# Layers one and two of a recommendation tower, cut into four strips of 32 columns and placed between the small matmuls of the per-sample products

## The chip, the cores and the metric

The kernel runs on one core of a Trainium2 chip. The metric is the device time in microseconds (us) of one execution. The engines named below are TensorE (PE for its matmuls, PEld for its weight loads), VectorE (DVE), ScalarE (ACT), GpSimd (POOL) and SyncE (SP, which only issues transfers here).

## The reference, cut to what matters

2048 samples, 26 tables of 128 columns, float32 throughout.

```python
all_emb = concatenate([bottom[:, None, :], e], axis=1)        # 2048 x 27 x 128, e = 26 gathered rows
gram = einsum('bfd,bgd->bfg', all_emb, all_emb)               # per sample 27 x 27 products
z = gram[:, TRIU_I, TRIU_J]                                   # the 351 pairs above the diagonal
h = concatenate([z, bottom], axis=1)                          # 2048 x 479
h = maximum(h @ W_top1 + b_top1, 0)                           # 479 -> 512  (layer one)
h = maximum(h @ W_top2 + b_top2, 0)                           # 512 -> 256  (layer two)
y = h @ W_top3                                                # 256 -> 1
```

## The kernel before, in words

**Tiles and chunks.** The samples are worked through in 16 tiles t of 128. Two tiles make a chunk c (chunk c holds tiles 2c and 2c+1, for c from 0 to 6); tiles 14 and 15 are chunks 7 and 8. The order of work is a list, `STEPS`, written by `first_window`, `window(t)` and `last_windows`; every engine walks the same list and does its own part of each step, in order. The steps are:

- `turn`: TensorE transposes four gathered embedding columns (L604, 4 matmuls); ScalarE copies the result into `embT` (L502).
- `pick p`: a small table is looked up by a matmul with one-hot columns. VectorE builds the one-hot columns one pick ahead (L432); TensorE multiplies them with the table's high and low part (L588 and L589, 20 or 16 matmuls of 256 to 512 columns) and then spreads the indices of a later pick (L561); ScalarE copies the result into `hotT` (L494).
- `gram t u` (u is 0 or 1, a *gram unit* below): TensorE computes the 27 x 27 products of 64 samples, one matmul per sample, each of 32 weight columns and 27 moving columns, in the four 32-column strips of the array in turn (L621). ScalarE copies unit 0 out of PSUM and VectorE unit 1 (L367).
- `hidden1 c y` (y is 0 or 1): half of layer one of chunk c, 8 matmuls of 128 weight columns and 256 moving columns (L638 on the bottom output, L642 on `zT`). ScalarE copies y = 0 and VectorE y = 1 into `h1T`. `hidden2 c`: layer two, 8 matmuls (L657), copied into `h2T` by VectorE. `y c`: the last layer, 8 matmuls in 32-column strips (L670), copied by ScalarE.

The profile counts a float32 matmul as two records, so a gram unit is 128 records and half of layer one is 16.

**The way through memory.** After `gram` unit 1 of a chunk's second tile, SyncE writes the chunk's products to `scratch` in DRAM (`write_products`, L278, four transfers, which wait for both copies of the last tile) and reads the pairs back, regrouped, into `zT` (`read_pairs`, L287, three transfers, which wait for all the writes). The semaphore `z_in` says that they have landed. `hidden1 c 0` is the first step that needs them: its first matmul works on the bottom output, and the wait stands ahead of the second.

**Other orders.** Before `gram t 0` TensorE waits for `emb_staged`, ScalarE's copies of tile t into `embT` (`stage(t)`, L518 and L520, which ScalarE starts when `gram t-1 1` is done), and for the copy of the tile's last turn. The three PSUM banks of `workP` go round over the steps gram, hidden1, hidden2 and y. GpSimd issues the 272 gathers (L361) in one stream and may be ten turns ahead of TensorE.

By *window t* this document means the stretch from the last gram unit of tile t-1 to the last gram unit of tile t, and by *mark* its beginning: the start of the first TensorE record after that unit.

## Time and profile before

| what | us |
|---|---|
| median of 3 runs | 385.23 (383.45 to 387.29) |
| span of the profiled execution | 382.8 |
| PE busy | 344.8 (90%) |
| POOL busy | 260.8 (68%), to about 346 |
| DVE busy | 225.6 (59%) |
| ACT busy | 133.2 (35%) |

The span is the time from the first to the last instruction of the profiled execution. A busy TensorE means that some matmul was under way, not that the array was at its peak: a record lasts longer than the distance to the next one's start, so the rate is read from the distance of starts. In a row on a stretch of time, the stretch is followed by its length, the busy times of PE, PEld, DVE, ACT and POOL with their numbers of instructions in brackets, the granted TensorE clock (1.00 is 2.4 GHz, 0.50 is 1.2 GHz), the busy share of the DMA engines and GB/s. In a row of a timeline, the start is followed by the length, up to the end of the last instruction of the row.

### The profile page before, as it was taken

The page shows a single profiled execution, that of the slowest core. Times are in us where ns is not written, and L with a number is a line of the kernel's source. Part 1 is how long each engine was busy: PE and PEld are TensorE (multiplying, and loading weights), DVE is VectorE, ACT ScalarE, POOL GpSimd, SP SyncE. Part 2 cuts the span into 40 slices and gives each one's busy share as a digit, 9 for nine tenths or more (in the row PEclk, how much of TensorE's full clock was granted, in tenths as well). Part 3 has the DMA queues.
Part 4 walks back from the last instruction along what each step waited for, and adds up shares of the span by engine and source line. Part 5 has one row for each costly group of instructions (what it writes and reads, how often), then busy time and mean ns, then how long its engine had stood idle before and what let it go on. Part 6 is the DMA issues. An engine that isn't in the chain of part 4 may idle for free.

```text
span 382.8 us, 12761 instructions
## 1 busy us (share of the span) xinstructions
PE 344.8 (90%) x5800; PEld 296.7 (78%) x5800; DVE 225.6 (59%) x181; ACT 133.2 (35%) x237; POOL 260.8 (68%) x280
## 2 busy tenths in 40 slices
PE   0677799899999999999999999999999989987975
PEld 0666687678887878878888877889888979876865
DVE  4799399999466655669666383647535705410121
ACT  2762453342251425124152334205252435155000
POOL 6777778777777777777777777777777777770000
PEclk9999899999999999999999999999999999999999
DMA  7966214456222532226322362225322632264130
GB/s 211 240 186 137 56 50 109 130 167 159 61 60 67 129 98 57 63 58 136 92 59 69 77 151 59 62 57 123 107 59 69 134 97 68 54 139 96 34 53 2
DMA packets 44602, 36.71 MB, mean 96 GB/s; under 512 B 33324, under 2 KB 38390, under 8 KB 44548
## 3 DMA queue, kind: packets, MB, share of 16 engines
q1 hardware_dynamic: 34169, 17.79, 19.7%
q0 software_dynamic: 8704, 17.84, 17.8%
q8 instruction: 46, 0.75, 0.8%
q10 hardware_dynamic: 1675, 0.26, 0.4%
q14 instruction: 8, 0.07, 0.1%
HBM read 29.67 MB, written 6.20 MB: 94 GB/s over the span
## 4 chain that ended last, share of the span: by engine, by line
PE 78%; DVE 8%; DMA 5%; issue 4%; ACT 3%; SPq 1%; ACTq 1%; DVEq 0%
PE featP L588 18%; PE featP L589 17%; PE workP L621 14%; PE workP L642 10%; PE workP L657 7%; PE featP L604 7%; DVE onehot L432 5%; PE workP L638 4%; DVE hot_lo L447 3%; PE idsP L561 2%; DMA embT<-table 2%; DMA scratch<-gram 1%; DMA w_sb<-table 1%; DMA zT<-scratch 1%; PE workP L670 1%
## 5 line engine op out<-in xcount | busy, mean ns | idle before, releaser
L361 POOL DMA_INDIRECT rows<-table,idx_all x272 | 259.9, 956 | 84.1 <-issue 81.1
L432 DVE TENSOR_TENSOR onehot<-idsP,rowid 125x1536 fp32r<-125x1536 f32 (+4 forms) x115 | 188.2, 1689 | 26.8 <-PE featP L589 25.8
L588 PE MATMUL featP<-onehot,hot_hi 125*128 125x512 f32 (+2 forms) x406 | 145.1, 366 | 15.3 <-DVE hot_lo L447 7.6
L589 PE MATMUL featP<-onehot,hot_lo 125*128 125x512 f32 (+2 forms) x406 | 140.7, 355 | 0.0
L588 PEld LDWEIGHTS featP<-onehot,hot_hi 125*128 125x128 f32 x406 | 78.4, 193 | 25.9 <-DVE hot_lo L447 7.9
L589 PEld LDWEIGHTS featP<-onehot,hot_lo 125*128 125x128 f32 x406 | 78.5, 193 | 7.5
L621 PEld LDWEIGHTS workP<-embT 128*32 128x32 f32 x4096 | 46.0, 110 | 25.9 <-issue 23.2
L621 PE MATMUL workP<-embT 128*32 128x27 f32 x4096 | 55.6, 196 | 11.3 <-issue 6.0
L494 ACT COPY hotT<-featP 128x512 f32<-128x512 f32 (+3 forms) x49 | 22.7, 473 | 96.5 <-PE featP L589 96.5
L642 PE MATMUL workP<-zT,w_sb 126*128 126x256 f32 (+1 forms) x216 | 47.7, 356 | 0.7 <-DMA zT<-scratch 0.7
L518 ACT COPY embT<-hotT 128x512 f32<-128x512 f32 (+1 forms) x44 | 35.7, 877 | 32.6 <-PE workP L621 25.4
L502 ACT COPY embT<-featP 128x512 f32<-128x512 f32 x68 | 38.2, 595 | 21.7 <-PE featP L604 21.2
L367 DVE COPY gram<-workP 128x432 f32<-128x432 f32 x16 | 9.7, 607 | 59.6 <-PE workP L621 53.4
L642 PEld LDWEIGHTS workP<-zT,w_sb 126*128 126x128 f32 x216 | 37.6, 190 | 5.8 <-DMA zT<-scratch 1.4
L604 PE MATMUL featP<-ident,rows 128*128 128x128 f32 x272 | 38.1, 275 | 0.0
L604 PEld LDWEIGHTS featP<-ident,rows 128*128 128x128 f32 x272 | 31.4, 141 | 4.3 <-issue 0.9
L657 PE MATMUL workP<-h1T,w_sb 128*128 128x256 f32 (+1 forms) x144 | 29.8, 360 | 2.7 <-ACT ysb L367 1.9
L657 PEld LDWEIGHTS workP<-h1T,w_sb 128*128 128x128 f32 x144 | 24.6, 190 | 5.8 <-ACT h1T L396 2.0
L394 DVE TENSOR_SCALAR h1T<-workP,b_sb 128x256 f32<-128x256 f32 (+1 forms) x18 | 7.4, 450 | 36.5 <-PE workP L642 36.5
L394 DVE TENSOR_SCALAR h2T<-workP,b_sb 128x256 f32<-128x256 f32 (+1 forms) x18 | 7.4, 450 | 23.9 <-PE workP L657 23.9
L367 ACT COPY gram<-workP 128x432 f32<-128x432 f32 x16 | 8.3, 520 | 36.8 <-PE workP L621 36.8
L638 PE MATMUL workP<-botT,w_sb 128*128 128x256 f32 (+1 forms) x72 | 20.7, 369 | 0.0
(32 smaller groups left out, 96.8 us busy)
## 6 DMA issues: line engine op xcount, KB each, us to landing
scratch<-gram SPq DMA_DIRECT2D x28, 189.0 KB
rows<-table,idx_all POOLq DMA_INDIRECT x272
zT<-scratch SPq DMA_DIRECT2D x21, 126.0 KB
embT<-table SPq DMA_DIRECT2D x2, 560.0 KB
w_sb<-table SPq DMA_DIRECT2D x2, 560.0 KB
botT<-bottom SPq DMA_DIRECT2D x8, 128.0 KB, 2.4
w_sb<-w SPq DMA_DIRECT2D x1, 1024.0 KB
w_sb<-table SPq DMA_DIRECT2D x2, 448.0 KB
```

Source lines behind the costliest of these rows:

```text
L361: nc.gpsimd.indirect_dma_start(rows[:, slot, m, :], None, tables[(COLD + HOT)[GROUP * g + m]], bass.IndirectOffsetOnAxis(ap=idx_all[:, k, ...
L432: nc.vector.tensor_tensor(onehot[:, j % 3, 0:hi - lo, 0:cols], idsP[0:HP, p % 2, 0:cols].unsqueeze(1).to_broadcast([HP, hi - lo, cols]), r ...
L494: op = nc.scalar.copy(hotT[:, n, at:at + (b - a) * P], featP[:, feat_at(step), a * P:b * P])
L502: nc.scalar.copy(embT[:, :, GROUP * g:GROUP * (g + 1)], featP[:, feat_at(step), :].rearrange("p (f b) -> p b f", f=GROUP)).then_inc(feat_f ...
L518: nc.scalar.copy(embT[:, :, NCOLD + a:NCOLD + b], hotT[:, a:b, at:at + P].rearrange("p f b -> p b f"))
L588: nc.tensor.matmul(acc, hot_hi[n][:, c, :], columns, start=c == 0, stop=False)
L589: last = nc.tensor.matmul(acc, hot_lo[n][:, c, :], columns, start=False, stop=c == CUT[n] - 1)
L604: last = nc.tensor.transpose(featP[:, feat_at(step), m * P:(m + 1) * P], rows[:, k % ROWS_RING, m, :], ident[:])
L621: last = nc.tensor.matmul(workP[32 * q:32 * q + 32, work_at(step), m * NF:(m + 1) * NF], embT[:, b, :], embT[:, b, 0:NF], start=True, stop ...
L638: nc.tensor.matmul(acc, w1_sb[:, 3, col], botT[:, half, cols], start=True, stop=False)
L642: last = nc.tensor.matmul(acc, w1_sb[0:K, kt, col], zT[0:K, kt, cols], start=False, stop=kt == 2)
L657: last = nc.tensor.matmul(acc, w2_sb[:, k, o * P:(o + 1) * P], h1T[:, k, 0:n], start=k == 0, stop=k == H1 // P - 1)
```

## The change

Layer one of chunks 0 to 5 and layer two of chunks 0 to 5 stop being steps of their own on TensorE. A table, `FUSED`, assigns them to gram units: layer one's first half to the two units of tile 2c+2 (four of its eight products in each), its second half to unit 0 of tile 2c+3 (all eight), and layer two to unit 1 of tile 2c+3 (all eight; for chunk 5 to the two units of tile 14). Each of these 8 matmuls of 128 weight columns becomes four matmuls of 32 weight columns, one per strip of the array, with the same 256 moving columns (`tower_strips`). Four of them (one *strip block* below) stand ahead of every 16 small matmuls where a unit takes four products, and ahead of every 8 where it takes eight. The unit waits at its start for everything that the layer's step waited for (`wait_tower`). In `window`, the last pick now stands between the two units in every window up to 13; before, layer one or two often stood there. Chunks 6 to 8 keep whole matmuls (`tower`). The steps stay in the list at the end of their unit for the engines that copy their results.

```diff
-        def tower_steps(t):
-
-            steps = []
-            for c, tiles in enumerate(CHUNKS[:LAST - 2]):
-                if t == tiles[-1] + 1:
-                    steps += [("hidden1", c, 0)]
-                if t == tiles[-1] + 2:
-                    steps += [("hidden1", c, 1)] + ([("hidden2", c, 0), ("y", c, 0)] if c < LAST - 3 else [])
-            return steps
+        FUSED = {}
+        for c in range(LAST - 2):
+            t = CHUNKS[c][-1] + 1
+            FUSED[("gram", t, 0)] = (("hidden1", c, 0), 0, 4)
+            FUSED[("gram", t, 1)] = (("hidden1", c, 0), 4, 8)
+            FUSED[("gram", t + 1, 0)] = (("hidden1", c, 1), 0, 8)
+            if c < LAST - 3:
+                FUSED[("gram", t + 1, 1)] = (("hidden2", c, 0), 0, 8)
+            else:
+                FUSED[("gram", t + 2, 0)] = (("hidden2", c, 0), 0, 4)
+                FUSED[("gram", t + 2, 1)] = (("hidden2", c, 0), 4, 8)
+        IN_GRAM = {step for step, _, _ in FUSED.values()}
 
...
+        def unit(t, u):
+
+            step = ("gram", t, u)
+            if step not in FUSED:
+                return [step]
+            tower, _, end = FUSED[step]
+            return ([tower] if end == 8 else []) + [step]
+
         def window(t):
 
             picks = [x for x in picks_from(t + 1) if t != 1 or x not in picks_from(2)[:2]]
-            tower = tower_steps(t)
-            late = [x for x in tower if x[0] == "y"]
-            tower = [x for x in tower if x[0] != "y"]
-            steps = []
-            if t % 2 == 0:
-                steps = picks + tower
-            else:
-                while picks or tower:
-                    steps += picks[:1] + tower[:1]
-                    picks, tower = picks[1:], tower[1:]
-            steps, middle = steps[:-1], steps[-1:]
             rows = turns(t)
             mixed = []
             while len(rows) > 2:
-                mixed += rows[:1] + steps[:1]
-                rows, steps = rows[1:], steps[1:]
-            return mixed + rows + steps + [("gram", t, 0)] + middle + [("gram", t, 1)] + late
+                mixed += rows[:1] + picks[:-1][:1]
+                rows, picks = rows[1:], picks[:-1][1:] + picks[-1:]
+            steps = mixed + rows + picks[:-1] + unit(t, 0) + picks[-1:] + unit(t, 1)
+            return steps + [("y", CHUNK_OF[t] - 1, 0)] * (t % 2 == 1 and 1 < t < CHUNKS[LAST - 3][-1] + 2)
 
...
-            rows = turns(NT - 2)
-            steps = rows[:2] + [("hidden2", c, 0)] + rows[2:] + [("gram", NT - 2, 0), ("y", c, 0), ("gram", NT - 2, 1)]
+            steps = turns(NT - 2) + unit(NT - 2, 0) + unit(NT - 2, 1) + [("y", c, 0)]
...
+                tower, first, end = FUSED.get(step, (None, 0, 0))
+                if tower and first == 0:
+                    wait_tower(tower)
                 for m in range(G // 2):
+                    if m * (end - first) % (G // 2) == 0 and end > first:
+                        tower_strips(tower, first + m * (end - first) // (G // 2))
                     for q in range(Q):
                         b = G * q + (G // 2) * u + m
                         last = nc.tensor.matmul(workP[32 * q:32 * q + 32, work_at(step), m * NF:(m + 1) * NF],
@@ -623,41 +628,53 @@
                     if m == G // 2 - 1:
                         last.then_inc(work_full, 1)
 
-            def hidden1(c, y):
-
-                step = ("hidden1", c, y)
+            def wait_tower(step):
+
+                kind, c, y = step
+                wait_work_free(step)
+                if kind == "hidden1" and y == 0:
+                    half, _ = part(c)
+                    pe.wait_ge(weights_in, 16 * 5)
+                    pe.wait_ge(bottom_in[half], 16 * ((c - (c == LAST)) // 2 + 1))
+                    pe.wait_ge(z_in[c % 2], 16 * 3 * (c // 2 + 1))
+                if kind == "hidden2":
+                    wait_work_copied(pe, ("hidden1", c, 0))
+                    wait_work_copied(pe, ("hidden1", c, 1))
+
+            def operands(step, k, i, out):
+
+                kind, c, y = step
                 n = len(CHUNKS[c]) * P
                 half, cols = part(c)
-                wait_work_free(step)
-                if y == 0:
-                    pe.wait_ge(weights_in, 16 * 5)
-                    pe.wait_ge(bottom_in[half], 16 * ((c - (c == LAST)) // 2 + 1))
-                for k in range(2):
-                    col = slice((2 * y + k) * P, (2 * y + k + 1) * P)
-                    acc = workP[:, work_at(step), k * CN:k * CN + n]
-                    nc.tensor.matmul(acc, w1_sb[:, 3, col], botT[:, half, cols], start=True, stop=False)
-                    if y == k == 0:
-                        pe.wait_ge(z_in[c % 2], 16 * 3 * (c // 2 + 1))
-                    for kt in range(3):
-                        last = nc.tensor.matmul(acc, w1_sb[0:K, kt, col], zT[0:K, kt, cols],
-                                                start=False, stop=kt == 2)
-                        if k == 1 and kt == 2:
-                            last.then_inc(work_full, 1)
-
-            def hidden2(c):
-
-                step = ("hidden2", c, 0)
-                n = len(CHUNKS[c]) * P
-                wait_work_free(step)
-                wait_work_copied(pe, ("hidden1", c, 0))
-                wait_work_copied(pe, ("hidden1", c, 1))
-                for o in range(H2 // P):
-                    acc = workP[:, work_at(step), o * CN:o * CN + n]
-                    for k in range(H1 // P):
-                        last = nc.tensor.matmul(acc, w2_sb[:, k, o * P:(o + 1) * P], h1T[:, k, 0:n],
-                                                start=k == 0, stop=k == H1 // P - 1)
-                        if o == H2 // P - 1 and k == H1 // P - 1:
-                            last.then_inc(work_full, 1)
+                if kind == "hidden2":
+                    return w2_sb[:, i, k * P + out.start:k * P + out.stop], h1T[:, i, 0:n]
+                at = (2 * y + k) * P
+                if i == 0:
+                    return w1_sb[:, 3, at + out.start:at + out.stop], botT[:, half, cols]
+                return w1_sb[0:K, i - 1, at + out.start:at + out.stop], zT[0:K, i - 1, cols]
+
+            def tower_strips(step, j):
+
+                k, i = j // 4, j % 4
+                n = len(CHUNKS[step[1]]) * P
+                for q in range(Q):
+                    strip = slice(32 * q, 32 * q + 32)
+                    weights, moving = operands(step, k, i, strip)
+                    last = nc.tensor.matmul(workP[strip, work_at(step), k * CN:k * CN + n], weights, moving,
+                                            start=i == 0, stop=i == 3)
+                if j == 7:
+                    last.then_inc(work_full, 1)
+
+            def tower(step):
+
+                wait_tower(step)
+                for j in range(8):
+                    k, i = j // 4, j % 4
+                    n = len(CHUNKS[step[1]]) * P
+                    weights, moving = operands(step, k, i, slice(0, P))
+                    last = nc.tensor.matmul(workP[:, work_at(step), k * CN:k * CN + n], weights, moving,
+                                            start=i == 0, stop=i == 3)
+                last.then_inc(work_full, 1)
```

The order of the instructions on TensorE in window 4, the end of it. Before, the last turns of tile 4 stand ahead of gram unit 4 0, then comes the first half of layer one of chunk 1 (L638, L642), then gram unit 4 1:

```order
L604 MATMUL featP<-ident,rows 128x128 [waits rows_in_1,feat_free]
L604 MATMUL featP<-ident,rows 128x128 x3
L621 MATMUL workP<-embT 32x27 [waits emb_staged,feat_free,work_dve]
L621 MATMUL workP<-embT 32x27 x63
L638 MATMUL workP<-botT,w1_sb 128x256 [waits bottom_in_1,weights_in,work_dve]
L642 MATMUL workP<-zT,w1_sb 128x256 [waits z_in_1]
L642 MATMUL workP<-zT,w1_sb 128x256 x2
L638 MATMUL workP<-botT,w1_sb 128x256
L642 MATMUL workP<-zT,w1_sb 128x256 x3
L621 MATMUL workP<-embT 32x27 [waits work_act]
```

After the change, the same turns stand ahead of the same unit (its small matmuls are L626 now), and behind it comes the window's last pick, on table `hot_hi_9`, which stood ahead of the last two turns before:

```order
L663 MATMUL workP<-botT,w1_sb 32x256 [waits weights_in,work_dve,bottom_in_1,emb_staged,z_in_1,feat_free]
L663 MATMUL workP<-botT,w1_sb 32x256 x3
L626 MATMUL workP<-embT 32x27 x16
L663 MATMUL workP<-zT,w1_sb 32x256 x4
L626 MATMUL workP<-embT 32x27 x16
L663 MATMUL workP<-zT,w1_sb 32x256 x4
L626 MATMUL workP<-embT 32x27 x16
L663 MATMUL workP<-zT,w1_sb 32x256 x4
L626 MATMUL workP<-embT 32x27 x16
L588 MATMUL featP<-onehot,hot_hi_9 128x512 [waits onehot_ready,feat_free]
```

What moved: the wait for `z_in_1` stood behind the 64 small matmuls and one matmul of layer one, and stands ahead of the whole unit now; the pick of 20 matmuls stood ahead of that wait and stands behind it now.

On TensorE at the end of window 3 (tile 3, layer two of chunk 0), before, layer two (L657) stands ahead of gram unit 3 1, and the last layer (L670) behind it:

```order
L657 MATMUL workP<-h1T,w2_sb 128x256 [waits work_dve,work_act]
L657 MATMUL workP<-h1T,w2_sb 128x256 x7
L621 MATMUL workP<-embT 32x27 [waits work_dve]
L621 MATMUL workP<-embT 32x27 x63
L670 MATMUL workP<-h2T,w3_sb 32x64 [waits work_dve,work_act]
```

After the change the last of the eight strip blocks of layer two has eight small matmuls behind it, and then comes the last layer (L687 now):

```order
L663 MATMUL workP<-h1T,w2_sb 32x256 x4
L626 MATMUL workP<-embT 32x27 x8
L687 MATMUL workP<-h2T,w3_sb 32x64 [waits work_dve,work_act]
```

What moved: 64 small matmuls stood between layer two and the last layer, which waits for VectorE's copy of layer two; eight stand there now.

## Rows read from the trace of the kernel before

**Rows 1.** The page: the chain that ended last, shares by engine

```profile
PE 78%; DVE 8%; DMA 5%; issue 4%; ACT 3%; SPq 1%; ACTq 1%; DVEq 0%
```

**Rows 2.** Stretches, their length and busy time: windows 2, 3, 4, 6, 8, 10, 12

```profile
82.36:104.68 22.32, 22.16 (x356) 18.31 (x348) 16.47 (x10) 8.04 (x14) 16.96 (x18) 1.00 0.44 108
104.68:125.80 21.12, 20.97 (x350) 17.45 (x343) 13.51 (x11) 6.60 (x11) 15.94 (x18) 1.00 0.24 61
125.80:145.71 19.91, 18.86 (x357) 15.52 (x351) 10.62 (x6) 7.48 (x14) 15.04 (x17) 1.00 0.48 113
...
170.71:193.63 22.92, 22.70 (x368) 18.66 (x366) 16.36 (x10) 8.09 (x15) 17.16 (x19) 1.00 0.44 105
...
214.74:235.49 20.75, 19.39 (x364) 15.90 (x351) 10.62 (x6) 7.46 (x14) 15.73 (x17) 1.00 0.47 112
...
260.28:280.73 20.45, 20.01 (x379) 18.25 (x368) 11.62 (x9) 7.91 (x18) 15.57 (x17) 1.00 0.47 113
...
297.97:316.54 18.57, 17.46 (x346) 15.52 (x347) 7.16 (x6) 7.29 (x14) 14.00 (x16) 1.00 0.48 116
```

**Rows 3.** Timeline (start, length) of TensorE, end of window 3 and window 4

```profile
120.47 3.72 PE L657 MATMUL workP<-h1T,w_sb 128*128 128x256 f32 x16
124.12 1.82 PE L621 MATMUL workP<-embT 128*32 128x27 f32 x128
125.80 0.45 PE L670 MATMUL workP<-h2T,w_sb 128*32 128x64 f32 x16
126.19 0.66 PE L604 MATMUL featP<-ident,rows 128*128 128x128 f32 x4
...
131.47 0.60 PE L604 MATMUL featP<-ident,rows 128*128 128x128 f32 x4
...
136.71 1.03 PE L604 MATMUL featP<-ident,rows 128*128 128x128 f32 x8
138.51 1.86 PE L621 MATMUL workP<-embT 128*32 128x27 f32 x128 [0.77 <-issue]
```

**Rows 4.** Timeline of SyncE's queue: the reads of chunks 0, 1, 4, 5, 6

```profile
91.16 3.09 SPq L287 DMA_DIRECT2D zT<-scratch  x3
...
134.45 2.33 SPq L287 DMA_DIRECT2D zT<-scratch  x3
...
270.15 2.35 SPq L287 DMA_DIRECT2D zT<-scratch  x3
...
306.33 2.34 SPq L287 DMA_DIRECT2D zT<-scratch  x3
...
343.12 2.33 SPq L287 DMA_DIRECT2D zT<-scratch  x3
```

**Rows 5.** Timeline of TensorE: layer one of chunk 6, last turns, unit 15 0

```profile
348.56 1.56 PE L642 MATMUL workP<-zT,w_sb 126*128 126x256 f32 x6 [0.67 <-DMA zT<-scratch]
...
351.69 1.04 PE L604 MATMUL featP<-ident,rows 128*128 128x128 f32 x8
353.79 1.28 PE L621 MATMUL workP<-embT 128*32 128x27 f32 x128 [1.06 <-issue]
```

**Rows 6.** L621 from 102.91 to 103.19: matmul durations, min/median/max in ns

```profile
L621 PE MATMUL workP<-embT x33: 192/192/213, 102.9 to 103.2; 128*32 128x27 f32 x33
```

**Rows 7.** L670 in window 4: weight loads and matmuls, min/median/max in ns

```profile
L670 PEld LDWEIGHTS workP<-h2T,w_sb x16: 105/108/110, 125.8 to 126.0; 128*32 128x32 f32 x16
L670 PE MATMUL workP<-h2T,w_sb x16: 216/219/243, 125.8 to 126.0; 128*32 128x64 f32 x16
```

**Rows 8.** Timeline of VectorE, end of window 3

```profile
124.23 0.88 DVE L394 TENSOR_SCALAR h2T<-workP,b_sb 128x256 f32<-128x256 f32 x2 [2.67 <-PE workP L657]
125.99 0.61 DVE L367 COPY gram<-workP 128x432 f32<-128x432 f32 x1 [0.89 <-PE workP L621]
```

**Rows 9.** Stretches as in Rows 2, TensorE's wait at 40 us (1.00, 0.50: clock)

```profile
40.00:43.30 3.30, 0.80 (x12) 0.59 (x13) 2.08 (x2) 2.97 (x6) 2.41 (x3) 1.00 0.19 52
...
43.95:47.37 3.42, 3.42 (x80) 3.36 (x80) 0.00 (x0) 0.52 (x1) 2.51 (x4) 0.50 0.16 44
```

**Rows 10.** Timeline of GpSimd: the last gather

```profile
344.78 0.95 POOL L361 DMA_INDIRECT rows<-table,idx_all  x1 [0.30 <-issue]
```

More of the change, by code:

```diff
@@ L684, in _ @@
                     gram_unit(x, y)
-                elif kind == "hidden1":
-                    hidden1(x, y)
-                elif kind == "hidden2":
-                    hidden2(x)
-                else:
+                elif kind == "y":
                     result(x)
+                elif step not in IN_GRAM:
+                    tower(step)
 def kernel(**inputs):
```

## The prediction

> **What bounds the kernel now.** I read the page first. The chain that ended last lies on TensorE for 78% [rows 1], and TensorE is busy in nearly all of every window [rows 2]: window 2 has 22.16 of its 22.32 us. So a microsecond put on or taken off TensorE's row of work counts, unless something else holds it. I then read TensorE's timeline for one window, to see what each step costs, and SyncE's queue beside it, for the pairs.
>
> What a step costs is the distance between the starts of its records [rows 3]. Layer two is 16 records, 3.72 us to the end of the last one, which itself takes 0.38, so 0.22 apart: 3.46 us for eight matmuls, half of layer one likewise. A gram unit lasts 1.82, its last record 0.19 of it, so its 128 records start over 1.63 us. Going from full width to the strips costs 0.1: layer two's last record starts at 123.81, and the unit at 124.12 and not 0.22 later. I take as much for the way back. A turn and a pick of four tiles stand between 126.19 and 131.47; the turn is 4 records 0.11 apart, so the pick is 4.85.
>
> A gram unit is not limited by the array. Unit 15 0 does the same 128 records in 1.28 - 0.19 = 1.09 us [rows 5], and at the start of a unit 33 records start within 0.28 us, also 8.5 ns apart [rows 6]. The other 0.54 us of an average unit are gaps in which no small matmul comes forward. I take it that the sequencer is late there; two of some 0.2 us in a unit would make it up.
>
> The second clock of the kernel is the way of the pairs through memory. The reads of chunk 6 are issued from 343.12 to 345.45 [rows 4], and TensorE, waiting for them, goes on at 348.56 [rows 5]: 3.1 us from the last issue to use. With the same 3.1, the pairs are there 15.0 us behind the mark of window 2 (91.16 + 3.09 + 3.1 - 82.36), 14.1 behind that of window 4, 15.3 in window 10 and 13.8 in window 12 [rows 2, 4]; for windows 6 and 8 I take 14.7, between their neighbours. The gram unit 4 0 starts 12.7 us behind its mark, and layer one's second matmul, which waits, only after it [rows 3]. So the order of before reaches that wait just when the pairs come.
>
> **What the strips save.** In y, sixteen records of strip matmuls with 64 moving columns all start within 0.24 us (0.45 less the last one's 0.22) [rows 3, 7]. A record of 64 columns is a quarter of the 0.22 of 256 columns, 0.054; sixteen in a row would take 0.86. So the four strips stream side by side, although the program gives each strip its four records in a row. A strip block of 256 columns then costs the array what the whole matmul did, 0.43 us, and while it streams, the sequencer fetches the small matmuls behind it. I take all gaps of a fused unit as hidden: with half of layer one in two units, 4 x 0.43 + 1.09 = 2.82 us a unit, with a whole step in one, 3.46 + 1.09 = 4.55, each 0.54 less than before.
>
> Here a rule of the Trainium skill speaks against the change: the page "TensorE: Matmul & The Clock Gate", in Part 3 under "The mechanism", says that weight loads go on beside running matmuls only where the row groups differ. All strips here use all rows. By it each record of a strip block would show its weight load; the trace disagrees in y, where the loads overlap with the matmuls of other strips. By the rule the time would be that of rival (a), by the trace the 0.43 above stands.
>
> **What the new order costs in even windows.** Unit t 0 now waits for the pairs at its start, and the window's last pick and both fused units stand behind that wait; before, unit t 0 and all picks stood ahead of it. The work ahead of the wait ends long before: in window 4, y and its wait 1.4, a turn 0.44, a pick 4.85, three turns 1.3 and 1 for the last copy make 9. So windows 2 to 12 last as long as the pairs take, plus two fused units with their switches (2 x 2.92) and the pick (4.95 with its switch; 3.75 in windows 10 and 12, whose pick has three tiles, three quarters of the columns).
>
> From window 4 on, the pairs start later too: VectorE copies layer two's result (0.88) before gram unit 1 [rows 8]. Layer two's last record now starts 0.4 us before the mark; VectorE follows 0.42 behind such a start, ends at 0.9 and copies the unit until 1.5, where it ended 0.8 behind the mark before. That is 0.7.
>
> Window 2: 15.0 + 10.8 = 25.8, before 22.3: +3.5. Window 4: 14.8 + 10.8 = 25.6, +5.7. Windows 6 and 8: 15.4 + 10.8 = 26.2, +3.3 and +5.45. Window 10: 16.0 + 9.6 = 25.6, +5.15. Window 12: 14.5 + 9.6 = 24.1, +5.5. Together +28.6 [rows 2].
>
> **Other terms.** y no longer has a gram unit between layer two and itself. From layer two's last record start to VectorE's copies and y is 0.42 + 0.88 + 0.1 = 1.4, of which the rest of the unit hides 0.4: a wait of 1.0 in each even window from 4 on. It lies ahead of the wait for pairs, which hides it; without that cover it is 5 us.
>
> In odd windows the strips save 1.1 (two units). Against it, two or three turns now stand right before unit t 0, which needs ScalarE's copy of the last. In window 4 this costs 0.77 now [rows 3]; it will cost 0.8 in windows 5 and 9, 1.0 behind three turns in 3 and 7, and 1.4 in 11, where the pick ahead is short (both worked out by ScalarE's 0.5 us a copy). So -0.1, -0.3, -0.1, -0.3, +0.3, and -0.54 for the one fused unit of window 13: -1.0.
>
> From window 14 on nothing is gained or lost. Layer one of chunk 6 waits for its pairs now [rows 5], and the work ahead of it still sums up to less than their way; behind it the order is the same.
>
> The clock: where TensorE was busy for only 0.80 of 3.30 us, the granted clock went to 0.50, that is from 2.4 to 1.2 GHz, for the 3.42 us behind it [rows 9]. The new waits leave TensorE idle for about 4.5 us in window 2, 5 to 7 in 4, 8, 10 and 12, and 3 in 6. A fused unit at half clock loses half of such a stretch, 1.7. Bounds: nothing, if the clock holds, and 6 x 1.7 = 10.2; I take five, 8.5, as the idle there is longer than in the row.
>
> **The sum** against the profiled 382.8: +28.6 - 1.0 + 8.5 = 418.9. The median of the runs is 2.4 above that span, so 421.
>
> **Rivals.**
> (a) *The strips are dearer than whole matmuls.* If each of a block's two records shows a weight load of 0.11 us [rows 7], a block costs 0.22 more, and 144 blocks 32: 453. The y rows speak against it, but they have 64 columns, not 256, and no small matmuls behind them. A smaller price, 0.1 a block for the passage between long and short records, would give 435.
> (b) *A smaller loss.* The pairs come sooner, as the transfers have less beside them while TensorE idles, and the clock holds: one us less in six windows and no 8.5 give 406. With three less, 394. Seven lags between 13.8 and 15.3 speak against much.
> (c) *The wait for pairs doesn't bind.* One mechanism puts it on the other side: the way through memory is short enough, 9 us in window 4 and not 14.8. Then 23 fused units save 12.4, y's waits cost 5 and the turns' 7: 382.8 or 0.5 below, and 385 as a median. Even with more saved, the last gather is issued at 345.73 [rows 10] and needs some 3 us, and its turn starts at 352.1 now [rows 5], so no more than 3.4 could come of it. The point where it decides is a lag of 9 to 11 us, far from any row.
> (d) *It does nothing*, because the waits move but the work behind them fits: the same time as (c).
>
> **Chances.** My forecast, with the wait binding and 406 to 436 as its range: 0.80. (a) beyond 436: 0.09. (b) below 406 but more than 1% slower: 0.06. (c) and (d): 0.03 within 1%, 0.02 faster. About 1% is what a measurement of this kernel can tell from no change. The range ends where the forecast's unknown costs do: 406 with no clock loss and pairs 1 us sooner, 436 with 0.1 more for each block. So slower 0.95, same 0.03, faster 0.02.
>
> **What would show it.** Right: TensorE idle for 4 to 7 us before the first L663 row in windows 2, 4, 8, 10 and 12, released by zT; their lengths at 25 to 27 us; the clock at 0.50 for some 3.4 us behind it. A fused unit with eight matmuls of layer two lasts 4.6 us where the clock is 1.00: if it lasts 5.5 or more, (a) holds. Waits of 1.0 before L687. Wrong: no idle ahead of L663, so that pairs come sooner than reckoned; or windows shorter than 24 us; or a clock that stays at 1.00 after such waits.

## The result, and the profile after

The changed kernel takes 425.01 us (421.85 to 425.7, 4 runs) beside 386.26 us (383.45 to 389.14, 4 runs) for the kernel before: ratio 1.1014, 95% interval 1.0951 to 1.1077. Predicted were 421 us, 406 to 436. The profiled execution spans 423.1 us, 40.3 more than the 382.8 of before.

The page of the changed kernel (L626 is the small matmul now, L663 the layers' matmul, L687 the last layer):

```profile
span 423.1 us, 14510 instructions
...
PE 347.6 (82%) x6664; PEld 286.6 (68%) x6664; DVE 225.8 (53%) x181; ACT 131.6 (31%) x237; POOL 260.3 (62%) x280
...
PEclk9999898998999789998999969999699959999999
...
q8 instruction: 53, 0.87, 0.9%
...
PE 60%; DMA 14%; DVE 9%; SPq 6%; issue 5%; ACT 4%; DVEq 0%; ACTq 0%
```

TensorE's busy time is only 2.8 us above that of before: nearly all of the loss shows as time in which it waits. On the chain, TensorE fell from 78% [rows 1] to 60%, while the transfers rose from 5% to 14% and SyncE's queue from 1% to 6%. That is the way of the pairs through memory.

What TensorE waits for, from the waits view (line waited at, releaser: us in total, times, longest):

```profile
PE workP L663 <- DMA zT<-scratch: 31.0, 6, 7.5
PE workP L687 <- DVE h2T L394: 6.3, 7, 1.0
...
PE workP L626 <- issue: 5.8, 7, 1.9
PE workP L663 <- issue: 4.8, 6, 0.8
```

Two different things carry the name "issue" here. The six waits at L663 each end 0.10 us behind the end of ScalarE's copy of a turn, like the 0.77 us ahead of unit 4 0 before [rows 3]: they are waits for that copy, which the view does not name. The waits at L626 lie inside units, where nothing is waited for, but for the one of 1.1 us at the start of unit 15 0, which is a turn's copy too.

Windows 2, 3, 4, 6, 8, 10, 12 and 14, with the columns of [rows 2]. The mark is taken right behind the start of the unit's last small matmul here (130.82 for window 4), and not at the next record (131.94), so that the new wait ahead of y counts in the even window, as it does in the prediction:

```profile
82.13:109.06 26.93, 23.42 (x397) 18.43 (x396) 16.24 (x9) 7.26 (x13) 20.53 (x22) 0.94 0.41 98
109.06:130.82 21.76, 20.26 (x454) 15.58 (x442) 12.63 (x9) 7.17 (x13) 16.27 (x19) 1.00 0.24 60
130.82:158.41 27.59, 20.82 (x414) 16.27 (x400) 11.50 (x8) 6.59 (x13) 20.89 (x23) 0.88 0.39 96
...
183.16:211.09 27.93, 23.51 (x431) 18.66 (x417) 17.21 (x11) 7.28 (x14) 16.90 (x18) 0.94 0.37 88
...
232.00:259.24 27.24, 19.71 (x414) 15.43 (x401) 11.49 (x8) 6.60 (x13) 15.12 (x16) 0.87 0.36 85
283.83:310.69 26.86, 21.28 (x431) 18.52 (x418) 12.41 (x11) 7.09 (x17) 15.12 (x16) 0.87 0.35 84
329.41:355.69 26.28, 17.93 (x408) 15.19 (x399) 8.00 (x8) 6.39 (x13) 16.80 (x18) 0.81 0.39 94
373.96:387.80 13.84, 8.84 (x358) 7.16 (x348) 1.48 (x3) 4.65 (x9) 1.89 (x2) 1.00 0.48 101
```

The six even windows together take 162.8 us where they took 124.8. They hold 38.0 of the 40.3 us. Windows 3 to 13 (odd) grew by 1.4 in sum, window 14 by 2.6 (11.22 before, 13.84 now), and the rest of the span, most of it behind window 14, shrank by 1.7.

The end of window 3 and window 4 on TensorE, to be laid beside [rows 3]:

```profile
126.30 0.64 PE L663 MATMUL workP<-h1T,w_sb 128*32 128x256 f32 x8
126.76 0.30 PE L626 MATMUL workP<-embT 128*32 128x27 f32 x16
126.88 0.62 PE L663 MATMUL workP<-h1T,w_sb 128*32 128x256 f32 x8
...
130.67 0.30 PE L626 MATMUL workP<-embT 128*32 128x27 f32 x16
131.94 0.45 PE L687 MATMUL workP<-h2T,w_sb 128*32 128x64 f32 x16 [0.97 <-DVE h2T L394]
...
137.60 1.47 PE L604 MATMUL featP<-ident,rows 128*128 128x128 f32 x12
144.87 1.08 PE L663 MATMUL workP<-botT,w_sb 128*32 128x256 f32 x8 [5.80 <-DMA zT<-scratch]
145.70 0.67 PE L626 MATMUL workP<-embT 128*32 128x27 f32 x32
146.14 1.09 PE L663 MATMUL workP<-zT,w_sb 126*32 126x256 f32 x8
```

Three things stand in it. The fused unit with layer two starts a strip block every 0.56 us and lasts 4.5 us at full clock. The work of window 4 that needs no pairs is over at 139.07, and the pairs come 5.80 us later. And behind that wait everything takes longer: a strip block and its 16 small matmuls take 1.27 us (144.87 to 146.14). At full clock it is 0.70 to 0.71, and the eight records last 0.64 instead of 1.08 (both can be seen in window 14 and at 126.30).

SyncE's queue and VectorE beside it, to be laid beside [rows 4, 8]:

```profile
132.38 4.06 SPq L278 DMA_DIRECT2D scratch<-gram  x4
139.74 2.33 SPq L287 DMA_DIRECT2D zT<-scratch  x3
```

```profile
130.92 0.88 DVE L394 TENSOR_SCALAR h2T<-workP,b_sb 128x256 f32<-128x256 f32 x2 [1.77 <-PE workP L663]
131.71 0.60 DVE L367 COPY gram<-workP 128x432 f32<-128x432 f32 x1
```

The clock, in the wait, behind it, and after its return (columns of [rows 2]):

```profile
140.00:143.85 3.85, 0.00 (x0) 0.00 (x0) 0.54 (x1) 0.00 (x0) 2.94 (x4) 1.00 0.45 137
143.85:150.67 6.82, 5.80 (x161) 4.12 (x162) 0.00 (x0) 0.40 (x1) 4.99 (x7) 0.50 0.22 60
150.67:154.00 3.33, 3.33 (x16) 2.70 (x15) 1.40 (x1) 0.12 (x1) 2.72 (x3) 1.00 0.24 64
```

The granted clock falls to 1.2 GHz while TensorE is still idle, and stays there for 5.80 us of work.

### The profile page after: what moved, and what is told of

It reads as the page before. It is cut to its first block, busy times and chain, and to the rows that moved or that the text cites. A ratio compares the mean times of both kernels' runs of the same rounds, so it can differ in the third digit from the quotient of the medians.

```text
span 423.1 us, 14510 instructions
## 1 busy us (share of the span) xinstructions
PE 347.6 (82%) x6664; PEld 286.6 (68%) x6664; DVE 225.8 (53%) x181; ACT 131.6 (31%) x237; POOL 260.3 (62%) x280
## 4 chain that ended last, share of the span: by engine, by line
PE 60%; DMA 14%; DVE 9%; SPq 6%; issue 5%; ACT 4%; DVEq 0%; ACTq 0%
PE workP L663 18%; PE featP L588 12%; PE featP L589 11%; PE workP L626 10%; DMA scratch<-gram 7%; PE workP L675 5%; DMA zT<-scratch 5%; DVE onehot L432 4%; SPq L278 4%; PE featP L604 3%; DVE hot_lo L447 2%; SPq L287 2%; ACT embT L518 2%; DMA w_sb<-table 1%; DVE h2T L394 1%
## 5 line engine op out<-in xcount | busy, mean ns | idle before, releaser
L432 DVE TENSOR_TENSOR onehot<-idsP,rowid 125x1536 fp32r<-125x1536 f32 (+4 forms) x115 | 188.5, 1689 | 91.1 <-PE featP L589 90.2
L588 PE MATMUL featP<-onehot,hot_hi 125*128 125x512 f32 (+2 forms) x406 | 146.2, 369 | 14.7 <-DVE hot_lo L447 5.9
L626 PEld LDWEIGHTS workP<-embT 128*32 128x32 f32 x4096 | 75.3, 119 | 37.7 <-issue 19.6
L626 PE MATMUL workP<-embT 128*32 128x27 f32 x4096 | 71.3, 200 | 8.8 <-issue 5.8
L663 PE MATMUL workP<-zT,w_sb 126*32 126x256 f32 x576 | 51.0, 428 | 0.0
L663 PE MATMUL workP<-botT,w_sb 128*32 128x256 f32 x192 | 18.0, 448 | 35.0 <-DMA zT<-scratch 31.0
L663 PEld LDWEIGHTS workP<-botT,w_sb 128*32 128x32 f32 x192 | 4.5, 117 | 39.3 <-issue 39.1
L663 PE MATMUL workP<-h1T,w_sb 128*32 128x256 f32 x384 | 28.0, 382 | 0.8 <-issue 0.8
L561 PE MATMUL idsP<-hot_idf,identR 128*128 128x512 f32 (+2 forms) x44 | 15.9, 366 | 4.0 <-DVE hot_idf L420 4.0
```

Source lines behind the costliest of these rows:

```text
L432: nc.vector.tensor_tensor(onehot[:, j % 3, 0:hi - lo, 0:cols], idsP[0:HP, p % 2, 0:cols].unsqueeze(1).to_broadcast([HP, hi - lo, cols]), r ...
L588: nc.tensor.matmul(acc, hot_hi[n][:, c, :], columns, start=c == 0, stop=False)
L626: last = nc.tensor.matmul(workP[32 * q:32 * q + 32, work_at(step), m * NF:(m + 1) * NF], embT[:, b, :], embT[:, b, 0:NF], start=True, stop ...
L663: last = nc.tensor.matmul(workP[strip, work_at(step), k * CN:k * CN + n], weights, moving, start=i == 0, stop=i == 3)
```

## The experiments

Two theories stood against each other. **The order**: the loss comes of the wait for the pairs at the head of unit t 0, with a pick and two units queued behind it, and of the half clock behind the idle. **The strips**: 32-column matmuls cost more than whole ones. A third question came up on the way, why versions without the wait for pairs did not come down to where the sums had them. Medians are compared with the runs of the kernel before on the same chip: 387.29 us for the first four, 386.32 for the next four, 387.52 for the last two. "Even windows" is the sum over windows 2, 4, 6, 8, 10 and 12: 124.8 before, 162.8 after.

### Undoing the order alone: the last pick back ahead of the wait

```diff
-            steps = mixed + rows + picks[:-1] + unit(t, 0) + picks[-1:] + unit(t, 1)
+            if t % 2 == 0:
+                steps = mixed + rows + picks + unit(t, 0) + unit(t, 1)
+            else:
+                steps = mixed + rows + picks[:-1] + unit(t, 0) + picks[-1:] + unit(t, 1)
```

> The changed kernel with one move: in even windows the last pick stands ahead of both gram units again; strips, interleaving and waits stay. If the loss is the work that stands behind the wait for pairs, the even windows 2 to 12, 162.8 us together after the change, shrink to about 128 (the pairs' lag of 14.5 to 16 plus two fused units of 5.8, little idle, the clock at 1.00): 390 us. If the strips or the fused units themselves are the loss, the order of one pick changes little and it stays above 415.

Measured: 396.51 us, ratio 1.0269 (1.0188 to 1.035). Even windows 136.4. It is 9.2 us above the kernel before where the change is 38.7 above it, so moving one pick per even window takes away 29.5. In its waits view the pairs hold TensorE for 8.7 us instead of 31.0, the gaps at the small matmuls have grown, and the clock falls in window 12 alone:

```profile
PE workP L629 <- issue: 9.2, 14, 1.2
PE workP L666 <- DMA zT<-scratch: 8.7, 4, 4.6
```

```profile
304.61:328.58 23.97, 18.31 (x408) 15.43 (x399) 7.74 (x8) 7.02 (x14) 16.70 (x18) 0.86 0.42 103
```

It is 6.5 us above the expectation: the half clock and 4.6 us of idle in window 12, where the pick ahead has only three tiles, and the issue gaps.

### Taking the wait away: layer one reads a buffer of zeros

```diff
+        zZ = sb("zZ", [P, CN])
...
-                    pe.wait_ge(z_in[c % 2], 16 * 3 * (c // 2 + 1))
+                    if c < LAST - 2:
+                        pe.wait_ge(zz_ready, 1)
+                    else:
+                        pe.wait_ge(z_in[c % 2], 16 * 3 * (c // 2 + 1))
...
+                if c < LAST - 2:
+                    return w1_sb[0:K, i - 1, at + out.start:at + out.stop], zZ[0:K, :]
```

> The changed kernel, but layer one of chunks 0 to 5 reads a buffer of zeros instead of the regrouped pairs (so the output leaves the pairs' part out there) and doesn't wait for them; all transfers and all matmuls stay. If the wait for pairs makes the whole loss, directly and by the clock: even windows of about 123 us together in place of 162.8, so 386 us, the same as before the change. If strips or the new order of waits on ScalarE and VectorE matter too, 400 or more.

Measured: 393.67 us, 1.0182 (1.0115 to 1.0249); even windows 132.1, the clock at 1.00 in all of them. It is 6.4 us above the kernel before, so the wait and what hangs on it make 32.3 of the change's 38.7 us. The expected 386 was not reached.

```profile
PE workP L671 <- issue: 9.6, 12, 0.8
PE workP L629 <- issue: 7.7, 10, 2.2
PE workP L695 <- DVE h2T L396: 6.0, 7, 1.0
```

The first row is a wait for data: all twelve end 0.10 us behind ScalarE's copy of a turn, as in window 2 (the copies end at 92.39, TensorE goes on at 92.49).

```profile
91.32 1.07 ACT L505 COPY embT<-featP 128x512 f32<-128x512 f32 x2
```

```profile
92.49 0.64 PE L671 MATMUL workP<-botT,w_sb 128*32 128x256 f32 x8 [0.77 <-issue]
```

The third row is the wait for VectorE's copy of layer two, which the wait for pairs had covered. The even windows are 7.3 us longer than before: y's waits are 4.4 of it, and the turns' copies 2.5 (six waits of 0.8 where three stood before). The strips were to save 6.5 in them (12 units of 0.54). Nothing of it is left, as the fused units have gaps of their own, 1.24 us in window 2 for one, and the pick between the units adds two passages between full width and strips. How the 6.5 divides between these is not worked out.

### The strips alone: kernel before, every layer cut in four strips, nothing moved

```diff
-                        last = nc.tensor.matmul(acc, w1_sb[0:K, kt, col], zT[0:K, kt, cols],
-                                                start=False, stop=kt == 2)
+                        for q in range(Q):
+                            at = (2 * y + k) * P + 32 * q
+                            last = nc.tensor.matmul(acc[32 * q:32 * q + 32], w1_sb[0:K, kt, at:at + 32], zT[0:K, kt, cols],
+                                                    start=False, stop=kt == 2)
```

The same is done to the matmul on the bottom output and to layer two, for all nine chunks: 216 matmuls become 864.

> The kernel before with every whole matmul of layers one and two of all nine chunks cut into four strips, in the old places and order, nothing interleaved: 216 strip blocks. If four strips stream side by side at the price of the whole matmul: 385 to 388 us, the same. If each record of a block shows its weight load (0.22 us a block): 386 + 47 = 433. If each block costs 0.1 for its beginning: 407.

Measured: 395.22 us, 1.022 (1.0143 to 1.0298), so 7.9 us for 216 blocks, 0.04 us each. By 0.22 a block it would be 433 and by 0.1 about 407 us, and both are excluded; it is not the 385 to 388 of a free cut either. The strips stream at the rate of whole matmuls: layer two's records from 120.51 (61 of the 64 in one row) last 3.89 us, with 16 whole ones at 3.72 in [rows 3]. The 7.9 us are not spread evenly. In the profiled spans windows 2 to 13 grew by 4.2 us; window 14 grew by 3.7 and window 15 by 2.9. Two gaps of 2.68 and 1.89 us inside units stand in window 14, one of 1.51 ahead of a matmul of layer one in window 15, and the clock is at 1.2 GHz from 350.86 to 357.69. So part of the 7.9 is a half clock behind the gaps, and 0.04 a block is a mean, not what a block costs the array:

```profile
120.51 3.89 PE L663 MATMUL workP<-h1T,w_sb 128*32 128x256 f32 x61
...
349.57 0.31 PE L621 MATMUL workP<-embT 128*32 128x27 f32 x11 [2.68 <-issue]
...
353.12 0.63 PE L621 MATMUL workP<-embT 128*32 128x27 f32 x27 [1.89 <-issue]
```

### Keeping the clock: dummy matmuls ahead of the wait

```diff
+                    for _ in range({0: 7, 1: 13, 2: 7, 3: 14, 4: 10, 5: 17}.get(c, 0)):
+                        nc.tensor.matmul(workP[:, work_at(step), 0:CN], w1_sb[:, 3, 0:P], botT[:, half, :],
+                                         start=True, stop=True)
                     pe.wait_ge(z_in[c % 2], 16 * 3 * (c // 2 + 1))
```

> The changed kernel with 7, 13, 7, 14, 10 and 17 whole matmuls of 0.43 us, whose result is overwritten, ahead of the wait for pairs in windows 2, 4, 6, 8, 10 and 12, so that TensorE is busy for most of each wait. The wait itself ends when it did. If half the clock behind the waits costs what the records of the changed kernel show (12.8 us: half of the time from the end of each wait to the clock's return): 412 us, and the clock at 1.00 behind each. If the clock costs nothing there: 425.

Measured: 417.66 us, where 412 was expected, 1.0802 (1.0732 to 1.0872); even windows 156.1. The clock is 1.00 in every window. From the first strip of layer one to the end of window 4 the changed kernel takes 13.58 us, and this one 10.90 for the same 342 records (first the changed kernel, then this one; columns of [rows 2]):

```profile
144.87:158.45 13.58, 13.58 (x341) 10.28 (x341) 4.49 (x2) 1.22 (x3) 10.23 (x12) 0.79 0.20 53
```

```profile
144.60:155.50 10.90, 10.90 (x342) 8.71 (x341) 4.49 (x2) 1.22 (x3) 8.16 (x10) 1.00 0.19 53
```

Over the six windows this part falls from 75.2 to 64.3 us, so the half clock cost 10.9. Only 8.3 us of it show in the time (30.4 above the kernel before, not 38.7), as the dummies outlast the wait: the layer's first record starts 4.2 us later in sum.

### The same order with whole matmuls

```diff
+                for j in range(first, end):
+                    tower_strips(tower, j)
                 for m in range(G // 2):
-                    if m * (end - first) % (G // 2) == 0 and end > first:
-                        tower_strips(tower, first + m * (end - first) // (G // 2))
...
-                for q in range(Q):
-                    strip = slice(32 * q, 32 * q + 32)
-                    weights, moving = operands(step, k, i, strip)
-                    last = nc.tensor.matmul(workP[strip, work_at(step), k * CN:k * CN + n], weights, moving,
-                                            start=i == 0, stop=i == 3)
+                weights, moving = operands(step, k, i, slice(0, P))
+                last = nc.tensor.matmul(workP[:, work_at(step), k * CN:k * CN + n], weights, moving,
+                                        start=i == 0, stop=i == 3)
```

> The changed kernel's order and waits, but each gram unit first does its layer's 4 or 8 products as whole matmuls and then its 64 small ones without a break: nothing is cut into strips or interleaved. If strips between small matmuls hide 0.54 us of gaps a unit in 25 units and the order is the loss: 425 + 13 = 438 us, with the same idle ahead of the pairs. If the strips are dearer than whole matmuls: below 425. If the strips save less than reckoned because instructions come late either way: between, some 425 to 432.

Measured: 428.73 us, 1.1096 (1.1005 to 1.1187). The whole of the interleaving is worth 3.7 us in the changed kernel, not the 13 that the expectation had. Windows 3, 5, 7 and 9 are 0.7 to 0.9 us longer than with strips: two units, so a fused unit saves 0.4. The even windows come to 162.6 us, the same as with strips, and here the pairs are waited for longer, 34.7 us and not 31.0:

```profile
PE workP L661 <- DMA zT<-scratch: 34.7, 6, 8.2
```

And window 14 takes 11.39 us with whole matmuls, in the same order in which it takes 13.84 with strips.

### Layer one later: its first half all in unit t 1

```diff
-            FUSED[("gram", t, 0)] = (("hidden1", c, 0), 0, 4)
-            FUSED[("gram", t, 1)] = (("hidden1", c, 0), 4, 8)
+            FUSED[("gram", t, 1)] = (("hidden1", c, 0), 0, 8)
```

> The changed kernel with layer one's first half (all eight products) in gram unit 1 of even tiles and unit 0 plain; the last pick still stands between them. The wait for pairs then comes 6.7 us of work later and is over in all windows but 12. If the place of the wait is the loss: even windows 2 to 12 together 128 us in place of 162.8, so 390. If the fused units themselves are the loss: above 415.

Measured: 399.12 us, 1.0343 (1.0252 to 1.0435); even windows 138.3. The pairs are waited for once, for 1.6 us. Of the 13.5 us by which the even windows are still longer than before, 7.2 are in windows 2 and 8. In window 2 TensorE stands 2.20 us without instructions inside unit 2 0, in window 8 it stands 1.25 us inside unit 8 0, and the half clock follows both times, from 96.42 and from 232.96 for 3.4 us:

```profile
95.37 0.32 PE L625 MATMUL workP<-embT 128*32 128x27 f32 x14 [2.20 <-issue]
...
232.77 0.33 PE L625 MATMUL workP<-embT 128*32 128x27 f32 x15 [1.25 <-issue]
```

Another 4.8 us are y's waits, which nothing covers here.

### A version meant to cover all waits

Layer one's first half in unit t 1, even windows with all picks ahead of both units, the turns of odd windows between picks, y two steps later, and chunk 5's layer two whole and in its old place:

```diff
+            if t > 1 and t % 2 == 0:
+                last = [("y", CHUNK_OF[t] - 2, 0)] if t > 2 else []
+                if len(picks) == 3:
+                    steps = rows[:1] + picks[:1] + rows[1:2] + picks[1:2] + last + rows[2:] + picks[2:]
+                else:
+                    steps = rows[:1] + picks[:1] + last + rows[1:] + picks[1:]
+                return steps + unit(t, 0) + unit(t, 1)
+            if t in (3, 5, 7, 9, 11):
+                steps = rows[:2] + picks[:1] + rows[2:] + picks[1:-1]
+                return steps + unit(t, 0) + picks[-1:] + unit(t, 1)
```

> A version meant to keep what the strips save: layer one's first half in unit 1 of even tiles with no step between the two units, a pick right ahead of unit 0 in even windows and in 5 and 9, y behind a pick of the next window, layer two of chunk 5 whole in its old place; 16 interleaved units in windows 2 to 13. By the sums of the prediction (0.54 saved a unit, no wait for y, pairs waited for by 1 us in windows 4, 8 and 12) windows 2 to 13 take 250 us in place of 252: 384 us, the same as before. If the later blocks of instructions cost more, as in the strips left in place: 388 to 392.

Measured: 390.18 us (10 runs), 1.0106 (1.0053 to 1.016). That is the 388 to 392 of the second theory in the expectation: the interleaved strips are still 1% slower than the kernel before, with y's waits in windows 2 to 13 gone and the even windows' turns covered by a pick. Window 12 has 3.56 us of the pairs' wait and half clock behind it, window 15 a gap of 2.51 us in a plain unit and half clock behind that:

```profile
310.77 1.08 PE L669 MATMUL workP<-botT,w_sb 128*32 128x256 f32 x8 [3.56 <-DMA zT<-scratch]
```

```profile
359.36 0.63 PE L632 MATMUL workP<-embT 128*32 128x27 f32 x28 [2.51 <-issue]
```

### Do the pairs' transfers make the gaps?

As in the second experiment, and nearly all bytes of the pairs' transfers of chunks 0 to 5 left out:

```diff
-                eng.dma_start(lines[q], gram[32 * q:32 * q + NF + 1, :, 0:n]).then_inc(gram_out, 16)
+                few = slice(0, 1 if c < LAST - 2 else NF)
+                eng.dma_start(lines[q][:, few], gram[32 * q:32 * q + NF + 1, few, 0:n]).then_inc(gram_out, 16)
...
+                if c < LAST - 2:
+                    eng.dma_start(zT[0:SHIFTS, kt, part(c)[1]], bottom[0:SHIFTS, 0:CN]).then_inc(z_in[c % 2], 16)
```

> As the kernel that doesn't wait for the pairs (layer one of chunks 0 to 5 on zeros), and now for chunks 0 to 5 the products' writes carry one column in 27 and the reads 14 partitions of another input, so nearly all of that traffic is left out. If the blocks of instructions come late because they share the transfer engines with that traffic, the gaps of 0.5 to 1.4 us inside the fused units of windows 2, 4 and 8 go, and the time falls by 3 to 6 from 393.7. If the gaps are the sequencer's own: within 1 of 393.7.

Measured: 389.81 us (10 runs), 1.0072 (1.003 to 1.0113). The two versions ran beside different runs of the kernel before; by their ratios to the kernel before, this one is 1.1% faster (1.0072 against 1.0182), about 4 us. The waits marked issue stay (the lines of the second experiment, here at L675 and L633). The twelve at L675 are again the turns' copies and say nothing on this question; those at L633 do:

```profile
PE workP L675 <- issue: 9.6, 12, 0.8
PE workP L633 <- issue: 7.4, 8, 1.9
```

So the pairs' traffic is at most a part of what makes the gaps: the one in window 2 is 0.90 us where it was 1.24, the longest, in window 14, 1.91 where it was 2.18, but in window 8 it is 1.35 where two of 0.41 stood. In the profiled spans 3.4 us of the gain are in the even windows, 3.0 of them in two units: unit 4 0 takes 3.0 us from its first to its last start where it took 5.0, and unit 8 0 takes 4.4 where it took 5.4. Each version has one profile, so it is not shown that the traffic slows these two units each time.

### The wait before the last layer

In the changed kernel, y is moved behind the first pick of the next window, where VectorE's copy of layer two is long done:

```diff
+                if t % 2 == 0 and t > 2 and len(rows) == 4:
+                    mixed += [("y", CHUNK_OF[t] - 2, 0)]
...
-            return steps + [("y", CHUNK_OF[t] - 1, 0)] * (t % 2 == 1 and 1 < t < CHUNKS[LAST - 3][-1] + 2)
+            return steps
```

> The changed kernel with y moved from the end of the odd windows behind the first pick of the next window. The wait of 1.0 us for layer two's copy goes. If that wait was hidden by the wait for pairs, as the prediction has it: 425 us as before, even windows as long as they were. If it lay on the path: 5 us less, 420.

Measured: 424.94 us, 1.099 (1.0909 to 1.107), against 1.1014 for the changed kernel: no difference. The waits view shows where the time went:

```profile
PE workP L665 <- DMA zT<-scratch: 36.2, 6, 8.4
```

The five waits of 1.0 us are gone and the pairs' waits are 5.2 us longer.

### A gain for the kernel before?

[Rows 3] show TensorE waiting 0.77 us for a turn's copy ahead of unit 4 0. In the kernel before, a pick is put between the last turn and that unit in windows 4, 8 and 12:

```diff
+            if t in (4, 8, 12):
+                return [("turn", t, 0), picks_from(t + 1)[0], ("turn", t, 1), ("turn", t, 2), ("turn", t, 3),
+                        picks_from(t + 1)[1], ("gram", t, 0)] + middle + [("gram", t, 1)]
```

> The kernel before, without any strips of layers one and two; in windows 4, 8 and 12 the second pick moves from between the turns to right ahead of gram unit 0, so that TensorE doesn't wait 0.77 us for the copy of the last turn. The pairs are there when they are needed. 3 x 0.77 less in these windows: 384 against 386. If the instructions or the last gathers hold it, the same 386.

Measured: 385.03 us (12 runs) against 387.52, 0.9969 (0.9931 to 1.0007). The interval holds no change. No version beats the kernel before by more than its measurement is uncertain.

## Why the prediction was right, and where its terms missed

**The mechanism.** The order was the cause, as predicted: one pick moved back takes away 29.5 of the 38.7 us, and taking the wait away 32.3. Idle TensorE ahead of L663, released by `zT`, stands in all six even windows (3.3, 5.8, 3.5, 6.3, 4.6, 7.5 us), and their lengths are 26.3 to 27.9 us. The prediction had 25 to 27, so three of the six are beyond its upper end; and it had 4 to 7 us of idle in windows 2, 4, 8, 10 and 12, where window 2 is below and window 12 above.

**The terms**, in the profiled spans:

| term | predicted | measured | difference |
|---|---|---|---|
| even windows, pairs' way and work behind it | +28.6 | +25.2 | -3.4 |
| clock | +8.5 | +12.8 | +4.3 |
| odd windows | -1.0 | +1.4 | +2.4 |
| window 14 | 0 | +2.6 | +2.6 |
| window 15 and the rest | 0 | -1.7 | -1.7 |
| sum | +36.1 | +40.3 | +4.2 |

The median was taken as the span plus 2.4 and is the span plus 1.9. That the time is met within 1% is in part luck: terms that were 9.3 us too low stand against terms that were 5.1 too high.

**The pairs' way.** Predicted were 15.0, 14.8, 15.4, 15.4, 16.0 and 14.5 us from the mark; L663 starts at 14.1, 14.1, 15.8, 14.6, 14.7 and 14.5. The later start behind VectorE's copy of layer two is there (130.92 and 131.71 above). In sum that is 3.5 us less than the 91.1 predicted. The way from the last issue to use, taken as 3.1 from one row of chunk 6, is 2.6 to 3.3 (in window 4 144.87 - 142.07 = 2.8) and makes only 0.6 of it. The other 2.8 are reads issued sooner behind the mark than predicted, by 1.2 us in window 10, 1.0 in window 8 and 0.4 in windows 2 and 4. The 0.7 for VectorE holds in window 4 (first write 1.56 us behind the mark, 0.87 before), but in windows 8, 10 and 12 the first write stood 1.5, 1.2 and 1.0 us behind the mark before already, so only 0.1 to 0.5 came on top. The first half of rival (b), pairs that come sooner, so held at half its size.

**The work behind the wait** was predicted at 10.8 us in window 4 and is 10.90 at full clock, with the dummies. The eight blocks of layer two take 4.5 us with 4.55 predicted. That part of the step was right where nothing interrupts a unit. Over six windows the prediction had 62.4 us and the version at full clock 64.3.

**The clock is the term that was mis-sized most**: "I take five, 8.5". Half the time from L663's start to the clock's return is 1.6, 2.9, 1.5, 1.5, 2.9 and 2.4 us in the six windows, 12.8 in sum, beyond the upper bound of 10.2 too. Two steps failed. Window 6 was counted out, with 3 us of idle expected in it; its idle was 3.5 us, and the clock fell there too. And each fall was sized by the one row of before, 3.4 us at half clock; here the half clock lasts 3.4 us twice only, in windows 2 and 6, 6.8 us in windows 4, 8 and 10, and 10.2 in window 12, part of it inside the idle.

Keeping the clock measured this term apart: 10.9 us less work time behind the waits. It is less than 12.8, and the gaps of the full-clock units are the likely rest, as slower units have fewer of them; this was not tried.

**The strips' saving** was 0.54 us a unit in the prediction and is 0.4. "I take all gaps of a fused unit as hidden" failed: gaps stay in fused units, such as 0.68 us at 119.49 and 0.74 at 320.70, and those two alone are 1.4 of the 2.4 us by which the odd windows missed. The other term of the odd windows, the waits for the turns' copies, was not too small: they are the 0.77 to 0.83 us at L663, 4.0 in windows 3 to 11 where 5.0 was predicted. In the even windows the strips save nothing (162.8 us, and 162.6 with whole matmuls in the same order). Behind the wait they are 1.7 us shorter in sum (75.2 against 76.9), but L663 starts 2.0 us later behind the marks in sum (87.7 against 85.7), 1.2 of it in window 6.

**Window 14** was said to neither gain nor lose. It lost 2.6 us, by two gaps inside its fused units (TensorE's timeline):

```profile
383.30 0.41 PE L626 MATMUL workP<-embT 128*32 128x27 f32 x27 [1.03 <-issue]
...
387.57 0.38 PE L626 MATMUL workP<-embT 128*32 128x27 f32 x20 [1.91 <-issue]
```

The reasoning had been that the pairs' wait behind it would take such time up. That holds for part of it: the wait for chunk 6's pairs, 0.67 us before [rows 5], is gone in window 15. But the gaps moved the end of unit 14 1 itself, from which the next pairs start.

**The y wait** came as predicted, 1.0 us at L687, and was hidden as predicted: moving y changed nothing. The 5 us that it was to cost without that cover are there too, 4.4 in the version that doesn't wait for pairs.

**The rivals.** (a), dearer strips, is excluded at both its prices: 0.04 us a block in place, and in the changed kernel's order strips are 3.7 us cheaper than whole matmuls. The rule of the Trainium skill weighed in the prediction ("TensorE: Matmul & The Clock Gate", Part 3, "The mechanism") would have put the in-place version at 433 us; it measured 395, so with 256 moving columns too the loads of one strip lie beside the matmuls of the others. (b) needed a clock that holds, and it fell six times. (c) and (d) fell with the first waits row: the wait binds for 31.0 us.

## What to carry to other kernels

Before a step is merged into another, look at what the merged step waits for, and at everything that is queued behind it up to the next wait of the same kind. Here the wait for the pairs moved ahead of a pick and a unit that had covered their way, and that cost ten times what interleaving saved. Price an idle stretch of TensorE with the half clock behind it: it added 11 to 13 us to 31.0 us of idle. When that wait is taken away, look for the short ones that it covered, here y's and the turns' copies. And count instructions where a unit is made of small matmuls, since gaps in which TensorE has none ate much of what the interleaving should have brought.

## What the runs showed of the hardware

- **Idle before, half clock after.** Waits of 3.3 to 7.5 us each were followed by 3.4, 6.8 or 10.2 us at 1.2 GHz. The fall came up to 5.5 us before TensorE started again (338.41 against 343.89 in window 12), so part of it cost nothing; with whole matmuls in the same order it once came 1.1 us after (98.01 against 96.87). Single idle stretches of 1.4 and 1.8 us in the version with the pick ahead were followed by no fall, but in the version with layer one later a fall followed 0.83, 0.38 and 1.25 us of idle within 4.2 us (window 8). The length of one idle stretch alone doesn't tell in these runs.
- **Column strips of 256 moving columns run side by side.** Each block of eight records costs 0.44 us up to the next small matmul's start (126.88 to 127.32 in layer two of window 3), as two records of a whole matmul cost 0.43.
- **TensorE runs out of instructions.** The profile has waits marked "issue" of up to 2.7 us inside runs of small matmuls, where nothing is waited for. The instructions come in packets on queue q8, 16 KB each: 46 packets for 12761 instructions before, 53 for 14510 after, 56 for 15353 with all strips in place. The traces have the time of each packet. In the eleven profiles other than the last experiment's, 143 waits of 0.5 us or more at 60 us or later are marked issue. 93 of them end 0.10 us behind ScalarE's copy of a turn. The other 50 all end 1.2 to 1.7 us behind the end of a q8 packet: in the changed kernel those at 119.49, 320.70, 383.30 and 387.57 end 1.39, 1.49, 1.40 and 1.49 us behind it. Such stretches make only some 6% of the time, so these gaps are waits for a packet of instructions. What makes a packet late is not shown. The longest gaps are 2.68 us with strips in place and 2.51 in the covered version, both late in the kernel, 2.20 at 95 us with layer one later, and 1.2 with whole matmuls in the changed order. The runs that changed the number of instructions changed their form too, so how the gaps grow with the number stays open.
